# In-place low halves, seven load buffers, and input loads moved to ScalarE's queue in a two-layer graph kernel

## The chip, the cores and the metric

The kernel runs on all 8 cores of one Trainium2 chip. Each core computes its own 1250 of the 10,000 nodes. The metric is the device time of the slowest core in microseconds. Engines are named as in the profile: PE is TensorE (PEld its weight loads), DVE is VectorE, ACT is ScalarE, POOL is GpSimd, SP is SyncE, which here only starts transfers.

## What is computed

```python
# x: 10000 x 128, adj: 10000 x 10000, fp32
h = item_feat @ W_item.T + b_item
x = layernorm(x + relu(adj @ h + x @ W_user.T + b_user))
msg = x @ W + B
weights = where(adj < 1, exp(-2 * (1 / adj - 1) ** 2), 0)
out = layernorm(x + weights @ msg)
```

Every core needs all 10,000 rows of the message, so it computes the first layer for all nodes; the second layer is computed for its own 1250 nodes only. The adjacency is therefore read whole by every core, about 400 MB.

## The kernel before

The adjacency comes in **units**. A stream unit holds two tiles of up to 128 source rows by one block of 1024 destination nodes (128x2048 numbers, 1 MB); there are eight such blocks and a narrow ninth. An own unit holds one tile by the core's own 1250 nodes (0.64 MB). 436 units are visited in a fixed order, one own unit after about every five stream units.

For each unit x four steps run on four engines:

- SP starts the load of `raw[x % 4]` (L481).
- ACT copies it to the rounded type float32r, `high[x % 3]` (L605).
- DVE subtracts to get the rest, `low[x % 3]` (L768).
- PE multiplies three times into the same sums: high by the features' high half (L818), high by the features' low half (L822), low by the features' high half (L827). A stream unit is 4 matmuls of 512 columns in each of the three.

There are 4 raw buffers and 3 each of high and low. Before load x, SP waits for the subtraction of unit x-4 (`low_ready`, L479). ACT's copy of unit x waits for its load and for PE's products of unit x-3 (`multiplied`, L604).

The features h are made on the way, in 20 **groups** of 4 tiles: an item load of 256 KB into one of three buffers (L460, on SP's queue), a product on PE (`features`, L796), a bias addition on DVE (L630), and a high and a low half on ACT (L535) and DVE (L637). Item load o waits for the product of group o-3, and stands in SP's queue between raw loads, by the units given in `place_stages`. Loads of x, one per block, stand there too (L474). The bias `b_item_bc` is loaded from ACT's queue (L526); the first addition on DVE waits for it.

ACT and DVE also make the second layer's weights from own units (L582 to L598, L752, L763), and PE applies them (`apply`, L862). Each engine runs its work in the written order. Tiles whose weights are made early are stored to DRAM from POOL's queue and read back into raw buffers after the last unit (L491).

Of the kernel before, what the change touches and what calls it, by code (L numbers as in the profile page):

```python
# [9 lines left out]
class Plan:  # L10
# [108 lines left out]
    def place_stages(self):  # L119
# [59 lines left out]
        self.groups_first = sum(x < 6 for x, _ in order)  # L179
        for o in range(1, self.groups_first):  # L180
            for stage, x in dict(feat_bias=o - 1, feat_high=o, feat_low=o).items():
                put(stage, x, o)
        for o, (x, _) in enumerate(order[self.groups_first:], self.groups_first):
            for stage, d in dict(item_load=9, features=6, feat_bias=2, feat_high=1, feat_low=1).items():
                put(stage, max(x - d, 3 if stage == "item_load" else 0), o)
# [6 lines left out]
def two_graph_layers(nc, adj, x_t, item_t, w_item_t, w_user_t, w_msg, b_item, b_user, b_msg, out):  # L192
# [13 lines left out]
    RAW, HALVES, WBUFS, MSGS, ITEMS = 4, 3, 3, 16, 3  # L206
# [7 lines left out]
    with ctx:  # L214
# [8 lines left out]

        feat_high = sb("feat_high", [P, TILES, D], F32R)
        feat_low = sb("feat_low", [P, TILES, D], F32R)
        raw = [sb(f"raw{i}", [P, SLOT]) for i in range(RAW)]
        high = [sb(f"high{i}", [P, SLOT], F32R) for i in range(HALVES)]
        low = [sb(f"low{i}", [P, SLOT], F32R) for i in range(HALVES)]
# [224 lines left out]
        def _(sync):  # L453

            def load_items(o):
                if o >= ITEMS:
                    sync.wait_ge(feat_product, o - ITEMS + 1)
                cols = sum(TILE[t] for t in group(o))
                at = pl.TILE_AT[group(o)[0]]
                sync.dma_start(item[o % ITEMS][:, 0:cols], item_t[:, at:at + cols]).then_inc(items_loaded[o % ITEMS], 16)  # L460

            for x in range(UNITS):
                if x < pl.groups_first:
                    load_items(x)
                for o in pl.stage("item_load", x):
                    load_items(o)
                for b in pl.stage("x_load", x):
                    if b == LAST:
                        sync.wait_ge(feat_low_ready, GROUPS)
                        sync.dma_start(x_last, x_t[:, pl.BLOCK_AT[b]:pl.BLOCK_AT[b] + pl.WIDTH[b]]).then_inc(x_last_loaded, 16)  # L470
                    else:
                        if b > 0:
                            sync.wait_ge(y_ready, 2 * b)
                        sync.dma_start(x_blk[:, 0:WIDE], x_t[:, pl.BLOCK_AT[b]:pl.BLOCK_AT[b] + WIDE]).then_inc(x_loaded, 16)  # L474
                for _ in pl.stage("own_x_load", x):
                    sync.wait_ge(y_ready, 2 * LAST)
                    sync.dma_start(x_blk[:], x_t[:, pl.OTHERS:N]).then_inc(x_own_loaded, 16)
                if x >= RAW:
                    sync.wait_ge(low_ready, x - RAW + 1)  # L479
                rows, cols = area(x)  # L480
                sync.dma_start(raw[x % RAW][0:rows, 0:cols], adj_of(x)).then_inc(raw_loaded[x % RAW], 16)  # L481
# [3 lines left out]
            for k, t in enumerate(pl.STORED):  # L485
                i = load_of[t]
                if k >= RAW:
                    sync.wait_ge(applied, apply_of[pl.STORED[k - RAW]] + 1)
                else:
                    sync.wait_ge(low_ready, i - RAW + 1)  # L490
# [32 lines left out]
        def _(act):  # L523
            nc.scalar.preload_act_table_set("natural_log_exp_and_others")
            act.dma_start(w_item_sb[:], w_item_t).then_inc(w_item_loaded, 16)
            act.dma_start(b_item_bc[:], b_item.rearrange("(a d) -> a d", a=1).to_broadcast([P, D])).then_inc(b_item_loaded, 16)  # L526
# [13 lines left out]
            for x in range(pl.LAST_X):  # L540
                for o in pl.stage("feat_high", x):
                    feature_high_half(o)
# [412 lines left out]
```

## Time and profile before

| What | us |
|---|---|
| median of 3 runs (1487.04 to 1489.5) | 1488.99 |
| the profiled execution's own time | 1496.89 |
| its span on the slowest core (core 3) | 1494.6 |
| the other cores' spans | 1478.7 to 1494.6 |
| PE busy in the span | 1372.9 |
| DVE busy | 1143.6 |
| ACT busy | 1072.8 |

The times by row below are from that profiled execution; 2.3 us of it lie outside the span. PE's busy time includes modelled ends of pipelined matmuls, so 92% busy doesn't mean that no time is lost between them. The profile's DMA share is the mean busy share of the core's 16 transfer engines. "Waits" name the engine that ended an idle time, and rows called PEld tell when a weight load, and so the matmul behind it, stood still.

### The profile page before, as it was taken

Reading aid. Unit: us, or ns where it says so; the run is one execution under the profiler, and the core shown is the slowest. Engines: PE = TensorE matmul, PEld = TensorE weight load, DVE = VectorE, ACT = ScalarE, POOL = GpSimd, SP = SyncE. Lnnn points to the kernel's source line nnn. Section 1 sums busy time; section 2 is a strip of 40 time slices with the busy share of each in tenths; the row PEclk is TensorE's granted clock in tenths of the full one; section 3 lists DMA queues with packets and bytes.
Section 4 is the critical chain, followed back from the end, with each engine's and each line's share of the span. In section 5 each row is a group of like instructions: output and inputs, shape, how many; then the busy total and the mean of one; then the engine's idle time right before and its main releaser. Section 6 shows DMA issues by size and latency. Waiting matters only on the chain.

```text
span 1494.6 us, 14945 instructions; the slowest of 8 cores (1478.7 to 1494.6 us)
## 1 busy us (share of the span) xinstructions
PE 1372.9 (92%) x5920; PEld 1043.1 (70%) x5920; DVE 1143.6 (77%) x998; ACT 1072.8 (72%) x796; POOL 9.0 (1%) x22
## 2 busy tenths in 40 slices
PE   4659898999999999999999999999999999999987
PEld 4547666777777767776777677777776777677874
DVE  2437876977797788777888798878877898788763
ACT  2236765777777778778888788878777887788941
POOL 0000000000000000000000000000000000000000
PEclk9878999999999999999999999999999999999998
DMA  6558989899989999998999899989998989887763
GB/s 169 186 185 287 315 276 315 306 325 301 305 295 316 286 308 314 313 305 294 328 308 318 297 326 316 322 276 326 303 322 283 326 299 332 288 301 248 228 225 96
DMA packets 72168, 428.58 MB, mean 287 GB/s; under 512 B 8113, under 2 KB 10387, under 8 KB 33443
## 3 DMA queue, kind: packets, MB, share of 16 engines
q1 hardware_dynamic: 69171, 418.27, 83.6%
q0 software_dynamic: 2064, 9.04, 1.6%
q8 instruction: 46, 0.75, 0.2%
q10 hardware_dynamic: 864, 0.33, 0.2%
q14 instruction: 23, 0.19, 0.1%
HBM read 419.61 MB, written 8.00 MB: 286 GB/s over the span
## 4 chain that ended last, share of the span: by engine, by line
DMA 45%; DVE 21%; ACT 16%; PE 11%; issue 7%; SPq 0%; DVEq 0%; ACTq 0%
DMA raw<-adj 43%; DVE low L768 15%; ACT high L605 11%; PE second_own L862 2%; PE stream L818 2%; ACT weights L598 2%; PE stream L827 2%; PE stream L822 2%; DVE weights L763 2%; DVE weights L752 2%; DMA x_own<-item_t 1%; ACT weights L594 1%; ACT weights L590 1%; ACT weights L582 1%; PE both_own L862 1%
## 5 line engine op out<-in xcount | busy, mean ns | idle before, releaser
L768 DVE TENSOR_TENSOR low<-raw,high 128x2048 fp32r<-128x2048 f32 (+5 forms) x436 | 886.0, 2043 | 289.4 <-ACT high L605 288.4
L605 ACT ACTIVATE high<-raw 128x2048 fp32r<-128x2048 f32 (+5 forms) x436 | 742.4, 1713 | 345.4 <-DMA raw<-adj 329.7
L818 PE MATMUL stream<-high,feat_high 128*128 128x512 f32 (+5 forms) x1422 | 398.4, 402 | 55.8 <-ACT high L605 47.4
L827 PE MATMUL stream<-low,feat_high 128*128 128x512 f32 (+5 forms) x1422 | 384.5, 392 | 19.4 <-DVE low L768 18.7
L822 PE MATMUL stream<-high,feat_low 128*128 128x512 f32 (+5 forms) x1422 | 373.5, 385 | 0.0
L818 PEld LDWEIGHTS stream<-high,feat_high 128*128 128x128 f32 (+3 forms) x1422 | 257.3, 192 | 126.1 <-ACT high L605 77.8
L827 PEld LDWEIGHTS stream<-low,feat_high 128*128 128x128 f32 (+3 forms) x1422 | 255.7, 191 | 103.7 <-DVE low L768 58.3
L822 PEld LDWEIGHTS stream<-high,feat_low 128*128 128x128 f32 (+3 forms) x1422 | 263.9, 191 | 53.8
L862 PE MATMUL second_own<-weights,msg 128*128 128x512 f32 (+1 forms) x268 | 126.2, 593 | 0.0
L763 DVE SCALAR_TENSOR_TENSOR weights<-raw 128x1250 f32<-128x1250 f32 (+2 forms) x76 | 110.5, 1454 | 0.9 <-PE both_own L862 0.9
L598 ACT ACTIVATE weights<-weights 128x1250 f32<-128x1250 f32 (+2 forms) x79 | 97.5, 1235 | 1.0 <-DVE weights L763 0.7
L594 ACT ACTIVATE weights<-weights 128x1250 f32<-128x1250 f32 (+2 forms) x79 | 97.6, 1236 | 0.0
L862 PEld LDWEIGHTS second_own<-weights,msg 128*128 128x128 f32 (+1 forms) x268 | 47.0, 190 | 35.2 <-issue 32.0
L827 PE MATMUL first_own<-low,feat_high 128*128 128x512 f32 (+3 forms) x158 | 54.1, 424 | 17.1 <-DVE low L768 17.0
L752 DVE SCALAR_TENSOR_TENSOR weights<-weights 128x1250 f32<-128x1250 f32 (+2 forms) x40 | 58.1, 1453 | 0.0
L585 ACT ACTIVATE weights<-weights 128x1250 f32<-128x1250 f32 (+2 forms) x40 | 49.4, 1235 | 8.5 <-DVE weights L752 8.4
L818 PE MATMUL first_own<-high,feat_high 128*128 128x512 f32 (+3 forms) x158 | 52.6, 414 | 0.0
L822 PE MATMUL first_own<-high,feat_low 128*128 128x512 f32 (+3 forms) x158 | 50.2, 399 | 0.0
L590 ACT ACTIVATE weights<-weights 128x1250 f32<-128x1250 f32 (+2 forms) x39 | 48.1, 1235 | 0.0
L582 ACT ACTIVATE weights<-weights 128x1250 f32<-128x1250 f32 (+2 forms) x39 | 48.1, 1235 | 0.0
L862 PEld LDWEIGHTS both_own<-weights,msg 128*128 128x128 f32 (+1 forms) x134 | 25.5, 190 | 32.0 <-issue 32.0
L827 PEld LDWEIGHTS first_own<-low,feat_high 128*128 128x128 f32 (+3 forms) x158 | 23.6, 189 | 30.7 <-DVE low L768 28.8
(116 smaller groups left out, 549.9 us busy)
## 6 DMA issues: line engine op xcount, KB each, us to landing
raw<-adj SPq DMA_DIRECT2D x288, 1024.0 KB
raw<-adj SPq DMA_DIRECT2D x73, 625.0 KB
raw<-adj SPq DMA_DIRECT2D x24, 837.0 KB
raw<-adj SPq DMA_DIRECT2D x16, 896.0 KB
early_weights<-weights POOLq DMA_DIRECT2D x9, 625.0 KB, 9.4
raw<-early_weights SPq DMA_DIRECT2D x9, 625.0 KB
x_blk<-x_t SPq DMA_DIRECT2D x8, 512.0 KB, 7.7
raw<-adj SPq DMA_DIRECT2D x8, 512.0 KB
```

The source lines that it names most:

```text
L582: nc.scalar.activation(w, w, ACT.Exp, scale=-2.0).then_inc(weighted, 1)
L590: nc.scalar.activation(w, w, ACT.Square, bias=-1.0).then_inc(act_squared, 1)
L594: nc.scalar.activation(w, w, ACT.Exp, scale=-1.0).then_inc(inverted, 1)
L598: nc.scalar.activation(w, w, ACT.Ln, bias=TINY).then_inc(logged, 1)
L605: nc.scalar.activation(high[x % HALVES][0:rows, 0:cols], raw[x % RAW][0:rows, 0:cols], ACT.Copy).then_inc(high_ready, 1)
L752: nc.vector.scalar_tensor_tensor(w, w, 2.0, w, ALU.subtract, ALU.mult).then_inc(dve_squared, 1)
L763: nc.vector.scalar_tensor_tensor(w, r, 1.0, r, ALU.is_lt, ALU.mult).then_inc(masked, 1)
L768: nc.vector.tensor_tensor(low[x % HALVES][0:rows, 0:cols], raw[x % RAW][0:rows, 0:cols], f32(high[x % HALVES][0:rows, 0:cols]), ALU.subtra ...
L818: nc.tensor.matmul(acc, feat_high[0:rows, t, :], move_high[0:rows, i * wide_all + at:i * wide_all + at + wide], start=starts and i == 0, s ...
L822: nc.tensor.matmul(acc, feat_low[0:rows, t, :], move_high[0:rows, i * wide_all + at:i * wide_all + at + wide], start=False, stop=False, sk ...
L827: last = nc.tensor.matmul(acc, feat_high[0:rows, t, :], move_low[0:rows, i * wide_all + at:i * wide_all + at + wide], start=False, stop=st ...
L862: last = nc.tensor.matmul(sums_own(2, j), message(t), w[0:TILE[t], at:at + wide], start=i == 0 and j < 2, stop=i == TILES - 1, skip_group_ ...
```

## The change

The subtraction now writes its result over the raw unit: the low buffers are a second name for the memory of the raw buffers. The memory of the three low buffers goes to three more raw buffers, 7 in all. A raw buffer is now free when PE has multiplied its unit, so load x waits for `multiplied` of unit x-7 (before: `low_ready` of unit x-4).

Item and x loads leave SP's queue for ACT's, where they stand ahead of the copy of their unit. The first three item loads are started there ahead of `b_item_bc`. Two groups (before: three) are multiplied ahead of the first unit; the product of group 2 follows unit 0, and from group 3 on products come five units ahead of their use (before: six). Item loads 3 to 6 are placed at units 0 to 2 (before: all at unit 3).

```diff
@@ place_stages
-        self.groups_first = sum(x < 6 for x, _ in order)
...
+        self.groups_first = 2
+        for stage, x in dict(feat_bias=1, feat_high=2, feat_low=2).items():
+            put(stage, x, 1)
...
+            for stage, d in dict(item_load=9, features=5, feat_bias=2, feat_high=1, feat_low=1).items():
+                if stage != "item_load" or o >= 3:
+                    put(stage, max(x - d, 0), o)
@@ two_graph_layers
-    RAW, HALVES, WBUFS, MSGS, ITEMS = 4, 3, 3, 16, 3
+    RAW, HALVES, WBUFS, MSGS, ITEMS = 7, 3, 3, 16, 3
...
+        raw_at = -(-nc.sbuf_base // 32) * 32
+        raw = [sb(f"raw{i}", [P, SLOT]) for i in range(RAW)]
+        low = [nc.alloc_sbuf_tensor_at(f"low{i}", [P, SLOT], F32R, offset=raw_at + i * SLOT * 4) for i in range(RAW)]
...
-        low = [sb(f"low{i}", [P, SLOT], F32R) for i in range(HALVES)]
@@ sync
                 if x >= RAW:
-                    sync.wait_ge(low_ready, x - RAW + 1)
+                    sync.wait_ge(multiplied, x - RAW + 1)
...
-                    sync.wait_ge(low_ready, i - RAW + 1)
+                    sync.wait_ge(multiplied, i - RAW + 1)
@@ scalar
+            def load_items(o):
+                if o >= ITEMS:
+                    act.wait_ge(feat_product, o - ITEMS + 1)
...
+            def load_inputs(x):
+                for o in pl.stage("item_load", x):
+                    load_items(o)
+                for b in pl.stage("x_load", x):
...
             act.dma_start(w_item_sb[:], w_item_t).then_inc(w_item_loaded, 16)
+            for o in range(ITEMS):
+                load_items(o)
...
             for x in range(pl.LAST_X):
+                load_inputs(x)
@@ vector
-                    nc.vector.tensor_tensor(low[x % HALVES][0:rows, 0:cols], raw[x % RAW][0:rows, 0:cols],
+                    nc.vector.tensor_tensor(low[x % RAW][0:rows, 0:cols], raw[x % RAW][0:rows, 0:cols],
```

SP's queue at the start of the program, before. `y` and `x_own` are the memory of the item buffers.

```order
L460 DMA y<-item_t 128x512
L481 DMA raw<-adj 128x2048
L460 DMA y<-item_t 128x512
L481 DMA raw<-adj 128x2048
L460 DMA x_own<-item_t 128x512
L481 DMA raw<-adj 128x2048
L460 DMA y<-item_t 128x512 [waits feat_product] x2
L460 DMA x_own<-item_t 128x448 [waits feat_product]
L460 DMA y<-item_t 128x512 [waits feat_product]
L481 DMA raw<-adj 128x2048
L460 DMA y<-item_t 128x512 [waits feat_product]
L481 DMA raw<-adj 128x2048 [waits low_ready] x2
```

The same place after.

```order
L461 DMA raw<-adj 128x2048 x7
L461 DMA raw<-adj 128x2048 [waits multiplied] x3
L461 DMA raw<-adj 112x1250 [waits multiplied]
L461 DMA raw<-adj 128x2048 [waits multiplied] x6
L461 DMA raw<-adj 110x1250 [waits multiplied]
```

SP's queue holds raw loads only: seven go out without a wait, where three did, and no raw load stands behind an item load.

ACT's queue from its first load of a constant on, before.

```order
L525 DMA w_item_sb<-w_item_t 128x128
L526 DMA b_item_bc<-b_item 128x128
L527 DMA w_user_sb<-w_user_t 128x128
L528 DMA w_msg_sb<-w_msg 128x128
L529 DMA b_msg_bc<-b_msg 128x128
L530 DMA b_user_col<-b_user 128x1
L535 ACTIVATE feat_high<-feat 128x512 [waits feat_ready]
L605 ACTIVATE high<-raw 128x2048 [waits raw_loaded0]
L535 ACTIVATE feat_high<-feat 128x512 [waits feat_ready]
L605 ACTIVATE high<-raw 128x2048 [waits raw_loaded1]
```

Its queue after, from the bias load on; three item loads stand just ahead of the first row, and the other constants are left to that same place.

```order
L539 ACTIVATE feat_high<-feat 128x512 [waits feat_ready]
L510 DMA y<-item_t 128x512 [waits feat_product] x2
L610 ACTIVATE high<-raw 128x2048 [waits raw_loaded0]
L510 DMA x_own<-item_t 128x448 [waits feat_product]
L610 ACTIVATE high<-raw 128x2048 [waits raw_loaded1]
L510 DMA y<-item_t 128x512 [waits feat_product]
L539 ACTIVATE feat_high<-feat 128x512 [waits feat_ready]
L610 ACTIVATE high<-raw 128x2048 [waits raw_loaded2]
L539 ACTIVATE feat_high<-feat 128x512 [waits feat_ready]
L610 ACTIVATE high<-raw 128x2048 [waits multiplied,raw_loaded3]
L510 DMA y<-item_t 128x512 [waits feat_product]
L610 ACTIVATE high<-raw 128x2048 [waits multiplied,raw_loaded4]
```

Here ACT's copies of units 1, 2 and 4 stand behind a wait for a feature product on PE, which they did not before.

## Rows read from the trace of the kernel before

**Rows 1.** Page, busy time by engine, and transfer share in 40 slices
```profile
PE 1372.9 (92%) x5920; PEld 1043.1 (70%) x5920; DVE 1143.6 (77%) x998; ACT 1072.8 (72%) x796; POOL 9.0 (1%) x22
...
DMA  6558989899989999998999899989998989887763
```

**Rows 2.** Page, the chain that ended last, shares by line
```profile
DMA raw<-adj 43%; DVE low L768 15%; ACT high L605 11%; PE second_own L862 2%; PE stream L818 2%; ACT weights L598 2%; PE stream L827 2%; PE stream L822 2%; DVE weights L763 2%; DVE weights L752 2%; DMA x_own<-item_t 1%; ACT weights L594 1%; ACT weights L590 1%; ACT weights L582 1%; PE both_own L862 1%
```

**Rows 3.** SP's waits, whole span: total us, times, longest
```profile
SPq L481 <- DVE low L768: 1141.9, 411, 8.2
SPq L460 <- PE second_own L796: 70.1, 7, 17.0
SPq L460 <- PE spare L796: 45.5, 8, 13.1
```

**Rows 4.** Engine busy time by stretch; last: granted clock, DMA share, GB/s
```profile
50.00:100.00 50.00, 30.80 (x117) 24.64 (x116) 22.65 (x18) 16.86 (x13) 0.00 (x0) 0.76 0.49 169
...
400.00:1250.00 850.00, 824.50 (x3455) 618.06 (x3454) 701.71 (x564) 670.75 (x483) 3.77 (x7) 1.00 0.92 309
...
1350.00:1450.00 100.00, 93.33 (x538) 79.53 (x539) 80.42 (x116) 74.80 (x68) 1.59 (x3) 0.97 0.71 230
```

**Rows 5.** Waits of ACT and of PE's weight loads, 400 to 1250 us
```profile
ACT high L605 <- DMA raw<-adj: 175.6, 122, 4.5
...
PEld stream L827 <- DVE low L768: 35.7, 68, 1.0
...
PEld stream L818 <- ACT high L605: 20.6, 33, 1.2
PEld first_own L827 <- DVE low L768: 15.4, 28, 1.0
```

**Rows 6.** Timeline of the middle: start us, us, engine, line
```profile
498.43 1.92 ACT L605 ACTIVATE high<-raw 128x2048 fp32r<-128x2048 f32 x1 [0.50 <-DMA raw<-adj]
...
501.34 1.09 PE L818 MATMUL stream<-high,feat_high 128*128 128x512 f32 x4
...
502.26 1.07 PE L822 MATMUL stream<-high,feat_low 128*128 128x512 f32 x4
...
503.77 2.29 DVE L768 TENSOR_TENSOR low<-raw,high 128x2048 fp32r<-128x2048 f32 x1 [1.10 <-ACT high L605]
```

**Rows 7.** First and last of 35 ten-us windows with DMA share 0.95 or more
```profile
400.00:410.00 10.00, 9.66 (x45) 7.32 (x44) 8.66 (x14) 6.29 (x6) 0.00 (x0) 1.00 0.99 332
...
1240.00:1250.00 10.00, 9.84 (x43) 7.36 (x42) 7.84 (x5) 7.28 (x5) 0.00 (x0) 1.00 0.95 326
```

**Rows 8.** The start: transfers issued by 12.3 us, with us to landing
```profile
y<-item_t SPq DMA_DIRECT2D x3, 256.0 KB, 12.8
...
b_item_bc<-b_item ACTq DMA_DIRECT2D x1, 64.0 KB, 11.0
```

**Rows 9.** Timeline of the start: SP, PE, ACT
```profile
13.57 1.89 ACT L605 ACTIVATE high<-raw 128x2048 fp32r<-128x2048 f32 x1
...
28.87 1.05 PE L796 MATMUL second_own<-w_item_sb,y 128*128 128x128 f32 x8
...
29.95 0.33 SPq L460 DMA_DIRECT2D y<-item_t  x1
30.32 0.43 SPq L481 DMA_DIRECT2D raw<-adj  x1
...
45.40 2.08 PE L818 MATMUL stream<-high,feat_high 128*128 128x512 f32 x4 [4.55 <-ACT high L605]
```

**Rows 10.** ACT's copies (L605) up to two times: busy, count, clock, share, GB/s
```profile
0.00:119.40 119.40, 29.85 (x16) 0.84 0.59 187
0.00:188.10 188.10, 62.22 (x34) 0.88 0.71 230
```

**Rows 11.** Page, two DVE operations of one shape: from raw, and in place
```profile
L763 DVE SCALAR_TENSOR_TENSOR weights<-raw 128x1250 f32<-128x1250 f32 (+2 forms) x76 | 110.5, 1454 | 0.9 <-PE both_own L862 0.9
...
L752 DVE SCALAR_TENSOR_TENSOR weights<-weights 128x1250 f32<-128x1250 f32 (+2 forms) x40 | 58.1, 1453 | 0.0
```

More of the change, by code:

```diff
@@ L178, in place_stages @@
         self.groups = [g for _, g in order]
-        self.groups_first = sum(x < 6 for x, _ in order)
[L180 to L185, printed above, removed]
+        self.groups_first = 2
+        for stage, x in dict(feat_bias=1, feat_high=2, feat_low=2).items():
+            put(stage, x, 1)
+        for o, (x, _) in enumerate(order[2:], 2):
+            for stage, d in dict(item_load=9, features=5, feat_bias=2, feat_high=1, feat_low=1).items():
+                if stage != "item_load" or o >= 3:
+                    put(stage, max(x - d, 0), o)
         self.LAST_X = 1 + max(x for _, x in self.at)
@@ L222, in sem @@
             return ctx.enter_context(nc.semaphore(name))
+        raw_at = -(-nc.sbuf_base // 32) * 32
+        raw = [sb(f"raw{i}", [P, SLOT]) for i in range(RAW)]
+        low = [nc.alloc_sbuf_tensor_at(f"low{i}", [P, SLOT], F32R, offset=raw_at + i * SLOT * 4) for i in range(RAW)]
         feat_high = sb("feat_high", [P, TILES, D], F32R)
         feat_low = sb("feat_low", [P, TILES, D], F32R)
-        raw = [sb(f"raw{i}", [P, SLOT]) for i in range(RAW)]
         high = [sb(f"high{i}", [P, SLOT], F32R) for i in range(HALVES)]
-        low = [sb(f"low{i}", [P, SLOT], F32R) for i in range(HALVES)]
         weights = [sb(f"weights{i}", [P, OWN]) for i in range(WBUFS)]
@@ L453, in _ @@
         def _(sync):
[L455 to L460, printed above, removed]
-            for x in range(UNITS):
[L463 to L477, printed above, removed]
+            for x in range(UNITS):
                 if x >= RAW:
-                    sync.wait_ge(low_ready, x - RAW + 1)
+                    sync.wait_ge(multiplied, x - RAW + 1)
                 rows, cols = area(x)
@@ L524, in _ @@
             nc.scalar.preload_act_table_set("natural_log_exp_and_others")
+            def load_items(o):
+                if o >= ITEMS:
+                    act.wait_ge(feat_product, o - ITEMS + 1)
+                cols = sum(TILE[t] for t in group(o))
+                at = pl.TILE_AT[group(o)[0]]
+                act.dma_start(item[o % ITEMS][:, 0:cols], item_t[:, at:at + cols]).then_inc(items_loaded[o % ITEMS], 16)
+            def load_inputs(x):
+                for o in pl.stage("item_load", x):
+                    load_items(o)
+                for b in pl.stage("x_load", x):
+                    if b == LAST:
+                        act.wait_ge(feat_low_ready, GROUPS)
+                        act.dma_start(x_last, x_t[:, pl.BLOCK_AT[b]:pl.BLOCK_AT[b] + pl.WIDTH[b]]).then_inc(x_last_loaded, 16)
+                    else:
+                        if b > 0:
+                            act.wait_ge(y_ready, 2 * b)
+                        act.dma_start(x_blk[:, 0:WIDE], x_t[:, pl.BLOCK_AT[b]:pl.BLOCK_AT[b] + WIDE]).then_inc(x_loaded, 16)
+                for _ in pl.stage("own_x_load", x):
+                    act.wait_ge(y_ready, 2 * LAST)
+                    act.dma_start(x_blk[:], x_t[:, pl.OTHERS:N]).then_inc(x_own_loaded, 16)
             act.dma_start(w_item_sb[:], w_item_t).then_inc(w_item_loaded, 16)
+            for o in range(ITEMS):
+                load_items(o)
             act.dma_start(b_item_bc[:], b_item.rearrange("(a d) -> a d", a=1).to_broadcast([P, D])).then_inc(b_item_loaded, 16)
@@ L809, in _ @@
                     stops = x == (pl.last_own_unit if b is None else pl.block_end[b])
-                    move_high, move_low = high[x % HALVES], low[x % HALVES]
+                    move_high, move_low = high[x % HALVES], low[x % RAW]
                     pe.wait_ge(high_ready, x + 1)
```

## Prediction, made before the run

> **What bounds the kernel now.** I read the page first: in 40 slices the transfer engines are busy for eight or nine tenths through the middle and less at both ends [rows 1]. The chain that ended last says what the end hangs on: 43% of it is raw loads, 15% the subtraction on DVE, 11% the copy on ACT [rows 2]. That mix is a loop, not a saturated engine: a buffer comes free when its subtraction ends, the next load starts, lands, is copied, is subtracted. SP's own waits confirm it: 411 of 436 raw loads waited for a subtraction, 1141.9 us in all [rows 3]. So the number of buffers sets how early a load starts, and with it the pace.
>
> Then I looked at the stretches. From 400 to 1250 us the transfers run at 309 GB/s with a share of 0.92; from 1350 to 1450 us the share is 0.71 and PE is busy for 93.33 of 100 us [rows 4]. The middle is limited by loads, the last block by PE. In the middle ACT waits for raw units 122 times, 175.6 us, 1.44 us each; PE's weight loads stand still for high or low for 35.7 + 20.6 + 15.4 = 71.7 us, 8.4% of 850 us [rows 5]. That 8.4% is all that PE can win there.
>
> The start is a third regime. Item loads stand in SP's queue and wait for products on PE, 70.1 + 45.5 us in 15 waits [rows 3], and hold back the raw loads behind them: the fourth raw load goes out at 30.32 us, right behind item load 6 [rows 9]. From 50 to 100 us only 169 GB/s move, and PE's clock is granted at 0.76 on average, a mix of both levels [rows 4]. Counting copies, unit 16 begins at 119.4 us and unit 34 at 188.1 us [rows 10].
>
> **The change in the middle.** Before, load x starts when the subtraction of x-4 has ended. Now it starts when PE has multiplied x-7. The copy of x-4 may not begin before that same event, since high has three buffers. So load x starts no later than the copy of x-4 can begin: at least one copy and one subtraction earlier, 1.92 + 2.29 = 4.2 us [rows 6]. A wait of ACT for a raw unit was 1.44 us in the mean and 4.5 us at most [rows 5]; 4.2 us would cover nearly all of them if the transfers themselves were not slowed.
>
> What is late next is the transfer engines. In the 35 of 85 ten-microsecond windows of that stretch in which their share is 0.95 or more, the mean is 327 GB/s, the first with 332, the last with 326 [rows 7]. So the rate can go from 309 to 327 with full queues. I take 321, two thirds of the way: queues will be full nearly always, but all eight cores will ask for more at once, and PE, with only 8.4% to give, will hold buffers now and then. The stretch is 188.1 to 1350 us, 1162 us: 1162 x (1 - 309/321) = 43 us. Ends: 0 us, if the rate stays at 309, and 1162 x 0.084 = 98 us, if loads are never late and PE sets the pace.
>
> Writing in place costs nothing: a DVE operation of one shape takes 1454 ns from raw and 1453 ns in place [rows 11]. PE's slots grow no slower either; its 4 matmuls start 0.92 us after the 4 before [rows 6]. SP loses nothing but waits. ACT gets 25 or so issues of 0.33 us [rows 9], 8 to 10 us in all, hidden by its 28% of idle time [rows 1]; without that cover they would cost 10 us. The x loads wait for additions five units back in the order, which are long done. In the last block and behind it PE is the pace, so I take 0 there, with 3 us either way for the read-back loads that now start up to three ahead.
>
> **The change at the start.** Now the copies of units 1, 2, 4, 6, 9, 11 and 13 stand behind an item load that waits for a product PE makes after the unit just before. Each such unit is a closed chain: issue 0.33, copy 1.92, subtraction 2.29, PE's last four matmuls 1.1, in all 5.6 us [rows 6, 9]. Queued behind that wait on ACT are the copy itself, the feature halves and, through them, DVE and PE. Unit 0 takes 5.3 us, the seven locked units 39.3, five free ones about 3.0 each (3 x 0.92 and a small gap), the own unit 1.7 (1250 of 2048 columns), eight products 1.05 each [rows 9]: together 5.3 + 39.3 + 15 + 1.7 + 8.4 = 70 us from the first copy to the end of unit 13. If PE ran all of it at its lower clock (2.08 us for four matmuls after an idle stretch [rows 9]), its twelve matmuls would outlast the subtraction: a locked unit 0.33 + 1.92 + 3 x 2.08 = 8.5 us, 2.9 more, a free one 3 x 2.08, some 3.3 more, a product 1 more: near 120 us. I take 80, nearer to the full clock, because idle pieces are some 2 us long where the row at the lower level follows 4.55 us.
>
> The first copy comes later. Before, it began at 13.57 us [rows 9], as the first bias addition needs the bias, which landed 11.0 us after its issue [rows 8]. Now three item loads, 768 KB, stand ahead of the bias in ACT's queue, against seven raw loads in SP's. If items share evenly by rows with raw loads of 8 KB a row, 384 rows of each kind, 3.9 MB, must pass: 13 us at 300 GB/s, 23 us at 169 GB/s [rows 4]. If they pass untouched by SP's queue, 768 KB at 169 GB/s are 4.5 us. So the first copy falls between 18 and 37 us; I take 27.
>
> On that row stands the Trainium skill, "DMA: Bandwidth & Descriptors", section "Queues, rings and completion order": each transfer engine goes round the queue rows that have work, a packet of each in turn, so a second issuing queue buys a turn, not an engine. By it the late end, 37 us, holds, and the forecast would be 10 us slower. The trace leans its way: 64 KB of bias took 11.0 us, beside item loads that took 12.8 us [rows 8].
>
> Unit 13 then ends at 27 + 80 = 107 us, and unit 16 is copied about then, 12 us ahead of 119.4. From there item waits lie three units or more back, as far as the copies' own wait on PE, so PE sets the pace to unit 34: 15 stream units of 2.75 us, 3 own units of 1.7, some ten products of 1.05, together 57 us, say 62 with gaps, against 68.7 before [rows 10]. Gain 12 + 6 = 18 us. Ends: 18 + 70 gives 31 + 9 = 40 us; 37 + 120 gives a loss of 38 us, of which 7 come back by unit 34, so -31 us.
>
> **Sum.** 18 + 43 + 0 = 61 us off the profiled 1496.9, or 1436. The median of the runs shown lies 7.9 us below the profiled time, so I forecast 1428 us.
>
> **Rivals.**
>
> Transfers don't get faster. Eight cores reading at once could already be at the limit, and a deeper queue only makes loads land later. For it: some windows with a share over 0.95 move less than the mean. Against: the 327 GB/s mean. Only the start's gain remains: 1489 - 18 = 1471 us.
>
> PE becomes the bound. All of ACT's 175.6 us of waits go, transfers follow, and the middle gives 98 us: 1489 - 18 - 98 = 1373 us. For it: 4.2 us against 1.44 us. Against: 309 x 1.084 = 335 GB/s would be needed throughout, above the mean of the full windows. The Trainium skill, "HBM Reference", section "Specifications", states about 358 GB/s for each of two cores that stream together; by that the rate is there and this rival holds. The trace's full windows stay at 327 in the mean.
>
> Slower. ACT's lock at the start is worse than the old wait in SP's queue: the first copy at 37 us and PE at its lower clock put the end of unit 13 at 157 us, 31 us lost by unit 34, and if the middle gives nothing the time is 1520 us. It decides where unit 16 is copied later than about 126 us and the middle stays at 309 GB/s. For it: seven closed chains in 14 units, and [rows 4] show the clock falling in a stretch as broken. Against: raw units lie ready, which before they did not.
>
> Nothing: start and middle both near zero, 1489 us.
>
> **How the numbers follow.** Forecast 0.61, unmoved transfers 0.16, PE-bound 0.12, slower 0.07, nothing 0.04. The forecast's own range, from the start's and the middle's ends near the values taken, is 1400 to 1455 us. To hold 8 in 10 it must reach the first rival but not PE's bound or the loss: 1388 to 1478 us. About 0.2% is what a measurement can tell from no change here. Faster: 0.61 + 0.16 + 0.12 = 0.89, less 0.02 for a start that eats the first rival's gain, 0.87. Slower 0.08, within 0.2% 0.05.
>
> **What would show it.** Right: ACT's raw waits between 400 and 1250 us fall below half, the transfer share rises to 0.95 or more with some 320 GB/s, SP's waits name PE, and a fifth more units have been copied by 120 us. The start is wrong if the first copy is not between 18 and 37 us, or if ACT's waits for products don't show ahead of units 1 to 13. The middle is wrong if the share rises but the rate stays at 309 GB/s (then the first rival), or if PE's gaps vanish (then the second). A subtraction longer than 2.3 us would speak against the in-place price of zero.

## The result and the profile after

| | before | changed |
|---|---|---|
| median of the runs, us | 1488.01 (1483.99 to 1489.5) | 1443.62 (1429.29 to 1448.6) |
| the profiled execution's own time | 1496.89 | 1442.97 |
| its span on the slowest core | 1494.6 (core 3) | 1441.2 (core 7) |

The ratio is 0.969, with a 95% interval of 0.9618 to 0.9762. The forecast was 1428 us with a range of 1388 to 1478: the time lies inside, 16 us above the forecast.

The page of the changed kernel, busy time, transfer share in 40 slices, and the chain by line. Here L823, L827 and L832 are the three products, L610 the copy, L773 the subtraction.

```profile
PE 1338.6 (93%) x5920; PEld 1038.0 (72%) x5920; DVE 1141.2 (79%) x998; ACT 1074.9 (75%) x796; POOL 9.0 (1%) x22
...
DMA  8569999999999999999999999999999999997771
...
PE stream L832 16%; PE stream L823 16%; PE stream L827 16%; DMA raw<-adj 15%; PE second_own L867 8%; DVE low L773 3%; ACT high L610 3%; PE first_own L832 2%; PE both_own L867 2%; PE first_own L827 2%; PE first_own L823 2%; DMA b_item_bc<-b_item 2%; DVE weights L768 1%; PE stream L846 1%; PE spare L890 1%
```

Against [rows 1, 2]: the eights in the middle of the transfer row are gone, and the chain runs less through loads (43% before, 15% now) and mostly through the products, because a product now frees the buffer. SP's waits for a free buffer, over the whole span, all end with PE's products:

```profile
SPq L461 <- PE stream L832: 1060.3, 350, 31.0
SPq L461 <- PE both_own L832: 155.2, 79, 3.5
```

Mind what such a chain means: PE ends these waits, yet the next sections show that PE is not what sets the pace.

The same stretch of the changed kernel as in [rows 4, 5]: busy times with clock, share and GB/s for two cores, the slowest first and then core 3; then the waits of ACT and of PE's weight loads on the slowest; then ACT's on core 3.

```profile
400.00:1250.00 850.00, 832.68 (x3571) 644.64 (x3570) 719.65 (x558) 695.14 (x496) 3.76 (x7) 1.00 0.98 320
...
400.00:1250.00 850.00, 845.23 (x3668) 664.18 (x3667) 739.00 (x571) 714.38 (x513) 3.77 (x7) 1.00 0.97 327
```

```profile
ACT high L610 <- DMA raw<-adj: 113.4, 98, 4.1
ACT high L610 <- PE stream L832: 36.2, 35, 1.9
...
PEld stream L823 <- ACT high L610: 18.8, 20, 2.7
PEld stream L832 <- DVE low L773: 15.0, 27, 0.7
PEld first_own L832 <- DVE low L773: 4.2, 7, 0.7
```

```profile
ACT high L610 <- PE stream L832: 85.2, 84, 2.1
ACT high L610 <- DMA raw<-adj: 47.9, 52, 4.0
```

On the slowest core the share rose from 0.92 to 0.98 and the rate from 309 to 320 GB/s. ACT's waits for raw units fell from 175.6 to 113.4 us, PE's from 71.7 to 38.0 us. The transfer engines are busy nearly all the time, and ACT still waits for loads. On core 3, which ends 29 us earlier, ACT waits less for loads (47.9 us) than for products (85.2 us), so PE stands close behind.

The subtraction, now in place (shortest, median and longest in ns):

```profile
L773 DVE TENSOR_TENSOR low<-raw,high x436: 731/2285/2296, 31.3 to 1391.9; 128x2048 fp32r<-128x2048 f32 x97, 128x1250 fp32r<-128x1250 f32 x19, 128x1674 fp32r<-128x1674 f32 x11, 112x2048 fp32r<-112x2048 f32 x5
```

It takes no longer than the 2.29 us of [rows 6].

The start of the changed kernel: what moved in the first 29 us, and transfers issued in them with their us to landing; ACT's queue; and the copies counted to two times, as in [rows 8 to 10].

```profile
DMA packets 1783, 7.62 MB, mean 263 GB/s; under 512 B 182, under 2 KB 591, under 8 KB 975
...
y<-item_t ACTq DMA_DIRECT2D x4, 256.0 KB, 9.3
...
b_item_bc<-b_item ACTq DMA_DIRECT2D x1, 64.0 KB, 24.0
```

```profile
28.24 0.63 ACT L539 ACTIVATE feat_high<-feat 128x512 fp32r<-128x512 f32 x1 [26.21 <-DVE feat L635]
...
29.33 1.91 ACT L610 ACTIVATE high<-raw 128x2048 fp32r<-128x2048 f32 x1 [0.47 <-issue]
37.26 0.33 ACTq L510 DMA_DIRECT2D x_own<-item_t  x1
37.64 1.91 ACT L610 ACTIVATE high<-raw 128x2048 fp32r<-128x2048 f32 x1 [6.40 <-PE spare L801]
44.05 0.33 ACTq L510 DMA_DIRECT2D y<-item_t  x1
```

```profile
0.00:109.40 109.40, 29.78 (x16) 0.97 0.71 225
0.00:171.40 171.40, 62.03 (x34) 0.98 0.80 253
```

The bias lands 24.0 us after its issue in place of 11.0, the first copy begins at 29.33 in place of 13.57 us, and ACT's queue is shut behind PE before unit 1 for 6.40 us. Eight units up to unit 13 waited for a product in this way, not the seven that I had listed: unit 8 did too, for 2.62 us. Still, unit 16 is copied at 109.5 us (119.4 before) and unit 34 at 171.5 us (188.1 before).

### The profile page after: what moved, and what is told of

It reads as the page before. It is cut to its first block, busy times and chain, and to the rows that moved or that the text cites. A ratio compares the mean times of both kernels' runs of the same rounds, so it can differ in the third digit from the quotient of the medians.

```text
span 1441.2 us, 14945 instructions; the slowest of 8 cores (1401.3 to 1441.2 us)
## 1 busy us (share of the span) xinstructions
PE 1338.6 (93%) x5920; PEld 1038.0 (72%) x5920; DVE 1141.2 (79%) x998; ACT 1074.9 (75%) x796; POOL 9.0 (1%) x22
## 4 chain that ended last, share of the span: by engine, by line
PE 69%; DMA 17%; DVE 6%; ACT 4%; issue 3%; ACTq 0%; DVEq 0%
PE stream L832 16%; PE stream L823 16%; PE stream L827 16%; DMA raw<-adj 15%; PE second_own L867 8%; DVE low L773 3%; ACT high L610 3%; PE first_own L832 2%; PE both_own L867 2%; PE first_own L827 2%; PE first_own L823 2%; DMA b_item_bc<-b_item 2%; DVE weights L768 1%; PE stream L846 1%; PE spare L890 1%
## 5 line engine op out<-in xcount | busy, mean ns | idle before, releaser
L773 DVE TENSOR_TENSOR low<-raw,high 128x2048 fp32r<-128x2048 f32 (+5 forms) x436 | 883.9, 2042 | 221.5 <-ACT high L610 220.8
L610 ACT ACTIVATE high<-raw 128x2048 fp32r<-128x2048 f32 (+5 forms) x436 | 744.2, 1713 | 264.0 <-DMA raw<-adj 178.5
L823 PE MATMUL stream<-high,feat_high 128*128 128x512 f32 (+5 forms) x1422 | 390.4, 396 | 52.3 <-ACT high L610 50.6
L832 PE MATMUL stream<-low,feat_high 128*128 128x512 f32 (+5 forms) x1422 | 375.8, 386 | 14.2 <-DVE low L773 13.8
L827 PE MATMUL stream<-high,feat_low 128*128 128x512 f32 (+5 forms) x1422 | 369.9, 382 | 0.0
L823 PEld LDWEIGHTS stream<-high,feat_high 128*128 128x128 f32 (+3 forms) x1422 | 255.2, 189 | 113.7 <-ACT high L610 68.0
L832 PEld LDWEIGHTS stream<-low,feat_high 128*128 128x128 f32 (+3 forms) x1422 | 256.5, 189 | 85.1 <-DVE low L773 38.1
L827 PEld LDWEIGHTS stream<-high,feat_low 128*128 128x128 f32 (+3 forms) x1422 | 261.5, 190 | 52.5
L832 PE MATMUL first_own<-low,feat_high 128*128 128x512 f32 (+3 forms) x158 | 51.8, 409 | 8.6 <-DVE low L773 8.5
L823 PE MATMUL first_own<-high,feat_high 128*128 128x512 f32 (+3 forms) x158 | 52.4, 413 | 0.1
L827 PE MATMUL first_own<-high,feat_low 128*128 128x512 f32 (+3 forms) x158 | 50.1, 398 | 0.0
L539 ACT ACTIVATE feat_high<-feat 128x512 fp32r<-128x512 f32 (+1 forms) x20 | 12.3, 617 | 40.2 <-DVE feat L635 30.4
```

The source lines that it names most:

```text
L610: nc.scalar.activation(high[x % HALVES][0:rows, 0:cols], raw[x % RAW][0:rows, 0:cols], ACT.Copy).then_inc(high_ready, 1)
L773: nc.vector.tensor_tensor(low[x % RAW][0:rows, 0:cols], raw[x % RAW][0:rows, 0:cols], f32(high[x % HALVES][0:rows, 0:cols]), ALU.subtract) ...
L823: nc.tensor.matmul(acc, feat_high[0:rows, t, :], move_high[0:rows, i * wide_all + at:i * wide_all + at + wide], start=starts and i == 0, s ...
L827: nc.tensor.matmul(acc, feat_low[0:rows, t, :], move_high[0:rows, i * wide_all + at:i * wide_all + at + wide], start=False, stop=False, sk ...
L832: last = nc.tensor.matmul(acc, feat_high[0:rows, t, :], move_low[0:rows, i * wide_all + at:i * wide_all + at + wide], start=False, stop=st ...
```

## Experiments

Each run was set against the kernel before on its own chip. Times of one kernel differ between groups, by some 6 us for the kernel before and some 10 us for the changed one, so ratios are compared. Most rows rest on 4 runs, the moved loads alone on 10 and two products of three on 2. The two kernels that are not in the table, half loads and one core, ran once each.

| Kernel | ratio to before, 95% interval | median us |
|---|---|---|
| changed, second time | 0.9729 (0.9707 to 0.9751) | 1453.88 |
| changed, third time | 0.9714 (0.9672 to 0.9757) | 1451.99 |
| buffers alone | 0.9659 (0.9622 to 0.9696) | 1442.56 |
| buffers alone, again | 0.9652 (0.9628 to 0.9676) | 1441.84 |
| moved loads alone | 0.9988 (0.9972 to 1.0004) | 1491.28 |
| changed, 5 raw buffers | 0.9885 (0.9856 to 0.9915) | 1477.21 |
| changed, two products of three | 0.9718 (0.9654 to 0.9782) | 1452.41 |
| changed, bias first | 0.9631 (0.9579 to 0.9683) | 1440.57 |
| changed, bias first, item waits unlocked | 0.9529 (0.9504 to 0.9553) | 1424.08 |
| the same, raw loads held for the bias | 0.9542 (0.9511 to 0.9573) | 1425.6 |

**The buffers alone.** The kernel before with the in-place halves and 7 buffers:

```diff
-    RAW, HALVES, WBUFS, MSGS, ITEMS = 4, 3, 3, 16, 3
+    RAW, HALVES, WBUFS, MSGS, ITEMS = 7, 3, 3, 16, 3
...
-                    sync.wait_ge(low_ready, x - RAW + 1)
+                    sync.wait_ge(multiplied, x - RAW + 1)
...
-                    move_high, move_low = high[x % HALVES], low[x % HALVES]
+                    move_high, move_low = high[x % HALVES], low[x % RAW]
```

> The kernel before with the first part alone: low halves written over the raw unit, 7 raw buffers, loads released by the products of unit x-7; item and x loads stay in SP's queue and three groups stay ahead of unit 0. Theory (two separate gains: the buffers give the middle, the moved loads give the start): the start stays as it was (unit 34 copied near 185 us on the slowest core), the middle runs at 320 to 328 GB/s with a share of 0.97, time near 1460 us (1448 to 1472). Rival (the moved item loads carry the gain, since raw loads no longer stand behind waits): the middle stays near 309 GB/s and the time near 1488 us.

Measured: 0.9659, 1442.56 us, below the expected 1448 to 1472. On the slowest core, 400 to 1150 us (all later windows are this stretch):

```profile
400.00:1150.00 750.00, 738.21 (x3187) 578.15 (x3185) 643.33 (x503) 619.98 (x444) 3.24 (x6) 1.00 0.97 323
```

The start is as before (first copy at 13.31 us, unit 34 copied at 185.5 us) and the middle at least as fast as in the changed kernel. The buffers alone give the whole gain, so nothing is left for the moved loads.

**The moved loads alone.** The changed kernel with 4 raw and 3 separate low buffers:

```diff
-    RAW, HALVES, WBUFS, MSGS, ITEMS = 7, 3, 3, 16, 3
+    RAW, HALVES, WBUFS, MSGS, ITEMS = 4, 3, 3, 16, 3
...
-                    sync.wait_ge(multiplied, x - RAW + 1)
+                    sync.wait_ge(low_ready, x - RAW + 1)
```

> The second part alone: item and x loads in ACT's queue and two groups ahead of unit 0, with 4 raw and 3 separate low buffers, loads released by the subtraction of unit x-4. Theory: the middle stays at 309 GB/s and a share of 0.92; at the start unit 34 is copied some 10 to 15 us earlier than in the kernel before; time near 1474 us (1466 to 1482). Rival: near 1444 us, as the whole change.

Measured: 0.9988, no difference by its interval, against an expected 1466 to 1482. The middle is as expected:

```profile
400.00:1150.00 750.00, 725.97 (x3033) 543.02 (x3032) 616.02 (x478) 592.61 (x424) 3.23 (x6) 1.00 0.90 307
```

Both theories miss on the time. The start is earlier as expected: unit 34 is copied at 176.4 us on the slowest core, 188.1 before. But that gain doesn't reach the end.

**Five buffers.**

```diff
-    RAW, HALVES, WBUFS, MSGS, ITEMS = 7, 3, 3, 16, 3
+    RAW, HALVES, WBUFS, MSGS, ITEMS = 5, 3, 3, 16, 3
```

> The changed kernel with 5 raw buffers in place of 7; all else as changed. Theory (how early a load may start sets the pace of the middle): a load now starts two units later, after the products of unit x-5, when ACT may at best begin the copy of x-2; the share falls below 0.92, the rate below 309 GB/s, time 1500 to 1570 us. Rival (the pace is the transfer engines' own, buffers are enough with 5): within 1% of 1444 us.

Measured: 0.9885, about 1% faster than before, where the theory had it slower and the rival within 1% of the changed kernel.

```profile
400.00:1150.00 750.00, 731.11 (x3089) 555.32 (x3088) 624.13 (x483) 600.52 (x430) 3.23 (x6) 1.00 0.93 313
```

```profile
ACT high L610 <- DMA raw<-adj: 134.7, 112, 5.1
ACT high L610 <- PE stream L832: 12.2, 13, 1.9
```

The direction of the theory stands: fewer buffers, lower share (0.93 against 0.98) and rate. Its price was wrong, as I took ACT to be as far ahead of PE as its three high buffers allow. It is not: ACT waited for PE only 13 times in the stretch, and for loads 112 times. PE follows each subtraction closely, and the products of x-5 are mostly done before the subtraction of x-4: between 400 and 1150 us, three quarters or more of the raw loads start before that subtraction ends, 0.8 to 1.0 us before it in the mean of each core. That is why this kernel is faster than the one before.

**Two products of three.** The products of the data's high half with the features' low half are left out:

```diff
-                    for i, t in enumerate(tiles):
-                        for acc, at, wide in pieces(x):
-                            nc.tensor.matmul(acc, feat_low[0:rows, t, :], move_high[0:rows, i * wide_all + at:i * wide_all + at + wide],
-                                             start=False, stop=False, skip_group_check=b is None)
```

> The changed kernel without one of the three products of each unit (high half of the data by the low half of the features is left out), so a third of PE's work on units is gone; all transfers stay. Theory (the transfer engines bound the middle now): the rate from 400 to 1150 us stays at 320 to 330 GB/s, only the start and the last block get shorter, time 1395 to 1420 us. Rival (PE bounds the middle now): the rate rises to 340 GB/s or more, time below 1370 us.

Measured: 0.9718, 1452.41 us, above both.

```profile
400.00:1150.00 750.00, 595.02 (x2198) 399.97 (x2198) 628.97 (x485) 609.23 (x435) 3.24 (x6) 0.96 0.98 317
```

PE is busy for 595 us of the stretch in place of 738 in the run of the buffers alone, and the rate stays at 317 GB/s (317 to 323 on the eight cores). So PE doesn't bound the middle. That the start and the last block get shorter with less PE work, as I expected, is wrong: unit 34 is copied at 172.7 us on the slowest core (171.5 in the changed kernel). From unit 408, the one copied at 1350 us before the change, to the end it takes 149.3 us (142.3). PE now waits for subtractions (136 us in the stretch), and its granted clock, a mean of its two levels of 1.2 and 2.4 GHz, fell to 0.96 there and over the span to between 0.923 and 0.943 on the cores. Whether the clock is why the ends are no shorter was not tried.

**Half loads.** In the kernel of the moved loads alone, from unit 4 on only half of each unit's columns are moved; the rest of the buffer is old data, so this output is not the reference's.

```diff
-                sync.dma_start(raw[x % RAW][0:rows, 0:cols], adj_of(x)).then_inc(raw_loaded[x % RAW], 16)
+                part = cols // 2 if x >= RAW else cols
+                sync.dma_start(raw[x % RAW][0:rows, 0:part], adj_of(x)[:, 0:part]).then_inc(raw_loaded[x % RAW], 16)
```

> The kernel of the moved loads alone (4 raw buffers, separate low ones), in which every adjacency load from unit 4 on moves only the first half of its columns; the other half of the buffer keeps what an earlier unit left there, and ACT, DVE and PE work on whole units as before. It shows the pace of the three engines when transfers are out of the way. Theory (transfers bound the middle of the changed kernel, and PE stands close behind): about 1.08 times as many units between 400 and 1150 us as in the kernel with whole loads (260 against 241), time 1385 to 1410 us. Rival (an engine bounds the changed kernel already): 1430 us or more.

Measured: 1381.45 us, just below the expected range. In the stretch the slowest core copied 260 units (249 in the changed kernel, whose other cores copied 253 to 257; 241 before), with a share of 0.62; ACT's copies (L610) alone, with their busy time and count:

```profile
400.00:1150.00 750.00, 449.54 (x260) 1.00 0.62 171
```

That is the pace of the three engines, with PE busy in all of the 750 us: 4% above what the slowest core of the changed kernel reaches, 1 to 3% above the others. Transfers bound the changed kernel's middle, and PE stands close behind.

**One core.** The changed kernel started on core 0 only; the rows of the others are copies of its own.

```diff
-    r = run_bass_kernel_spmd(nc, in_maps, core_ids=list(range(CORES)))
-    return np.concatenate([r.results[core]["out"] for core in range(CORES)], axis=0)
+    r = run_bass_kernel_spmd(nc, in_maps[:1], core_ids=[0])
+    first = r.results[0]["out"]
+    return np.concatenate([first] * CORES, axis=0)
```

> The changed kernel started on one core only, with that core's own share of the work as before; the other seven cores do nothing and their rows of the output are copies. Theory (the rate in the middle is limited by what the cores share, since within a pair of cores one gains what the other loses): the rate from 400 to 1150 us rises to 333 to 345 GB/s, where the engines' own pace takes over, and the span falls to 1375 to 1395 us. Rival (the limit is the core's own 16 transfer engines): 320 to 328 GB/s with a share of 0.97, span 1400 to 1440 us.

Measured: 1372.84 us, span 1370.8 us, below the expected 1375 to 1395; the rate, 332 GB/s, a hair under the expected 333. The copies in the stretch, ACT's waits there, and the rate in 40 slices of the page:

```profile
400.00:1150.00 750.00, 449.50 (x260) 1.00 0.91 332
```

```profile
ACT high L610 <- PE stream L832: 113.1, 108, 2.4
ACT high L610 <- PE both_own L832: 1.7, 3, 0.6
ACT weights L603 <- DVE weights L768: 0.7, 2, 0.4
```

```profile
GB/s 299 218 207 353 319 390 393 334 311 343 325 356 308 319 358 341 326 292 372 333 325 329 357 317 338 310 335 334 352 315 318 357 332 334 285 328 239 243 228 35
```

Alone, ACT never waits for a raw unit in the middle: the same program, instruction for instruction, runs at the engines' pace of 260 units, and its transfers are not even full (0.91), with slices of up to 393 GB/s. With eight cores, the same chip gave the changed kernel 314 to 327 GB/s. So the limit of 314 to 329 GB/s in all runs with seven buffers and eight cores is not the core's own 16 transfer engines; it is something that the cores share.

**The bias first.**

```diff
             act.dma_start(w_item_sb[:], w_item_t).then_inc(w_item_loaded, 16)
+            act.dma_start(b_item_bc[:], b_item.rearrange("(a d) -> a d", a=1).to_broadcast([P, D])).then_inc(b_item_loaded, 16)
             for o in range(ITEMS):
                 load_items(o)
-            act.dma_start(b_item_bc[:], b_item.rearrange("(a d) -> a d", a=1).to_broadcast([P, D])).then_inc(b_item_loaded, 16)
```

> The changed kernel with the bias load ahead of the first three item loads in ACT's queue; nothing else. Theory (the late first copy, 29 us against 13 us before, comes from the bias behind 768 KB of items): the first copy begins at 12 to 17 us, unit 16 is copied 10 to 15 us earlier than in the changed kernel, the mean of the cores' spans falls by 8 to 15 us, the time near 1432 us (1420 to 1444). Rival (the raw loads beside it hold the bias up, wherever it stands): first copy after 22 us, time unchanged.

Measured: 0.9631 against 0.9729 for the changed kernel on that chip. Its transfers at the start, on the slowest core, with us to landing:

```profile
y<-item_t ACTq DMA_DIRECT2D x4, 256.0 KB, 14.3
...
b_item_bc<-b_item ACTq DMA_DIRECT2D x1, 64.0 KB, 10.1
```

The bias lands after 10.1 us in place of 24.0, so its late landing did come from the items ahead of it. But the first copy begins at 22.54 us, not at 12 to 17: now the items, loaded beside the raw loads, land last, and the second item load's product closes ACT's queue. The expected start failed. The time came out as expected, but by the start alone (unit 16 about 4 us earlier over the cores) it can't be explained. The paragraph on the slowest core comes back to that.

**Item waits unlocked.** On top of that, each item load from number 5 on (the first is number 0) stands at least three units behind the product that it waits for:

```diff
-            for stage, d in dict(item_load=9, features=5, feat_bias=2, feat_high=1, feat_low=1).items():
-                if stage != "item_load" or o >= 3:
-                    put(stage, max(x - d, 0), o)
+            made = {} if o == 2 else made
+            made[o] = 0 if o == 2 else max(x - 5, 0)
+            for stage, d in dict(features=5, feat_bias=2, feat_high=1, feat_low=1).items():
+                put(stage, max(x - d, 0), o)
+            if o >= 3:
+                put("item_load", max(x - 9, made[o - 3] + 3) if o >= 5 else 0, o)
```

> As the run with the bias first, and each item load from the fifth on stands at least three units behind the feature product that it waits for, so ACT's queue is not closed behind PE in units 1 to 13. Theory (the closed chains cost about 2 us each): no wait of ACT for a feature product of more than 1 us after unit 1, unit 16 copied by 75 to 85 us, the mean of the cores' spans 10 us or more below that run, time near 1422 us (1408 to 1436). Rival (early units can't gain, since transfers bound the rest): unit 16 earlier, time the same within 0.3%.

Measured: 0.9529, 1424.08 us, the fastest of all and below both kernels of this case (0.9729 for the changed one beside it). ACT's waits in its first 150 us:

```profile
ACT high L613 <- DMA raw<-adj: 25.0, 18, 3.9
ACT feat_high L542 <- DVE feat L638: 21.1, 6, 16.1
ACT high L613 <- PE second_own L804: 7.3, 4, 3.2
```

Beside that, the changed kernel's in the same window:

```profile
ACT feat_high L539 <- DVE feat L635: 30.4, 6, 26.2
ACT high L610 <- PE spare L801: 22.8, 5, 6.4
ACT feat_high L539 <- PE second_own L801: 9.8, 2, 4.9
ACT high L610 <- issue: 7.2, 2, 6.8
ACT weights L599 <- PE second_own L801: 4.9, 1, 4.9
...
ACT high L610 <- DMA raw<-adj: 1.4, 1, 1.4
```

The closed chains are all but gone: after unit 1, two waits for a product of 2.3 and 1.7 us are left, where I expected none over 1 us. Unit 16 is copied at 74.6 to 80.5 us on the cores, and the middle's state, waits for raw loads, begins in the start already. The median is 29.8 us below the changed kernel's in this group: 13.3 by the bias first, 16.5 by the unlocked waits. The mean of the cores' spans fell with it, by 17 us from the run with the bias first. Here a faster start did reach the slowest core, so the rival, within 0.3%, falls.

**Raw loads held for the bias.** On top of that, the first item load stands ahead of the bias, and SP holds raw loads from unit 1 on until the bias is there:

```diff
+                if x == 1:
+                    sync.wait_ge(b_item_loaded, 16)
```

> The kernel of the unlocked item loads, with the bias behind the first item load alone, and SP's queue holding the raw loads from unit 1 on until the bias has landed. Theory (the bias is late because its rows take turns with the rows of raw loads, 8 KB each): first copy at 9 to 14 us in place of 22 to 27, unit 34 some 8 to 12 us earlier, mean of the cores' spans lower by 5 to 10 us, time 1412 to 1422 us. Rival (loads held back cost what the copy gains): unit 34 where it was, time unchanged within 0.3%.

Measured: 0.9542, 1425.6 us. The first copy begins at 14.74 us on the slowest core, just outside the expected 9 to 14. It is not the bias itself that came sooner: it landed 9.7 us after its issue, with one item load ahead of it (10.1 us with none ahead, beside raw loads). The item loads did, 10.0 us after their issue in the median in place of 14.0. So the theory on the bias isn't shown. Unit 34 is copied where it was (144.5 to 151.1 us on the cores, 141.8 to 150.4 in the kernel without the hold), and the mean of the cores' spans stayed too (1406.9 and 1406.7 us). The rival was right on the time.

**Both on one chip again.** The buffers alone and the changed kernel:

> The buffers alone once more, beside the changed kernel on one chip. If the moved loads are worth what their earlier start shows, this is 10 us or more slower than the changed kernel. If what the start gains is lost again, the two are within 5 us of each other.

> The changed kernel beside the buffers alone on one chip: ratio to the kernel before 0.965 to 0.975.

> The changed kernel as it is, on the chip of this group, so that the others can be set against it: ratio to the kernel before 0.962 to 0.976, mean of the cores' spans some 10 us below that of the run with the buffers alone.

Measured: 0.9652 for the buffers alone, 0.9714 for the changed kernel beside them, 0.9729 for it in the other group: the moved loads as they stand give nothing on top, and here rather cost some 10 us (1440.6 to 1443.14 against 1444.97 to 1457.45 us). Neither of the two outcomes that I had named for this pair came. The mean of the cores' spans, expected some 10 us lower with the moved loads, was the same on this chip: 1430.2 against 1430.3 us. What differs is how far the slowest core lies above that mean, 20 us against 10. This is seen core by core in the profiled execution of the changed kernel's third time, spans with the mean clock:

```profile
core 0: 1412.7 us, clock 0.985
core 1: 1431.5 us, clock 0.984
core 2: 1450.4 us, clock 0.988
core 3: 1447.9 us, clock 0.989
core 4: 1455.7 us, clock 0.985
core 5: 1453.0 us, clock 0.986
core 6: 1426.6 us, clock 0.990
core 7: 1417.7 us, clock 0.990
```

Its cores 0 and 5 in the middle:

```profile
400.00:1150.00 750.00, 743.14 (x3226) 583.17 (x3224) 651.24 (x513) 626.55 (x452) 3.24 (x6) 1.00 0.98 327
...
400.00:1150.00 750.00, 728.34 (x3093) 557.38 (x3092) 626.99 (x486) 609.38 (x435) 3.23 (x6) 1.00 0.97 314
```

Cores 2 to 5 move 314 to 317 GB/s with full engines, the other four 324 to 327. The buffers alone gave 324 to 327 on all eight on this chip.

## Why the prediction was right, and where not

**What bounds the kernel: right.** The loop over the buffers was the bound, and freeing it moved the share to 0.98. The trace after and the buffers alone show it. Writing in place cost nothing, as I said: 2285 ns in the median, 2291 before.

**The middle: right in mechanism, its size not.** I took 321 GB/s; the slowest core ran at 320. For the time I took the stretch from the copy of unit 34 to 1350 us, where unit 408 was copied before the change. On the slowest core this stretch took 1162.2 us before and 1127.4 in the changed kernel: 34.8 us, not 43. With the buffers alone it took 1111.9 and 1106.5 us in their two profiled executions, a gain of 50.3 and 55.7 us. So 43 us are too little for the buffers by themselves and too much beside the moved loads. Of the ends of my range, PE's 8.4% stands as a bound: half loads copied 260 units against 241, 8% more. The loads do start earlier, as I said: in the changed kernel between 400 and 1150 us, load x starts 6.3 us before the subtraction of x-4 ends on the slowest core (5.3 to 6.0 on the others), where I had at least 4.2. But from its start to the copy of its unit it takes 13.8 us there (8.0 on the slowest core before), so the transfers use up most of the lead. The sentence that 4.2 us "would cover nearly all" of ACT's waits was qualified by the transfers, and rightly: 113.4 of 175.6 us remain, so the sign that I gave, "below half", failed on this core (core 3 has 47.9 us). The sign of a fifth more units by 120 us nearly held: 20 against 17 on the slowest cores.

**What is late next: half right.** Full transfers, yes; but I spoke of the transfer engines, and the one-core run shows that the core's engines could do more. The Trainium skill's "HBM Reference", section "Specifications (TRN2)", puts the share of a core at about 358 GB/s when both cores of a pair stream. No run here with eight cores came near it over the middle: 314 to 329 GB/s is what full queues moved with seven buffers. Whether the shared part is a pair's memory was not tried.

**The start: right as a sum of its own, wrong in the total.** First copy forecast at 27 us, measured 29.33; unit 16 at about 107 us, measured 109.5; unit 34 forecast at 170 us, measured 171.5. The bias landed 24.0 us after its issue, 13.0 later than before. My sum for even turns between rows of items and of raw loads, 3.9 MB, gives 15 us at the 263 GB/s that moved in the first 29 us; no turns at all would have given some 3 us. The rule of the Trainium skill, "DMA: Bandwidth & Descriptors", section "Queues, rings and completion order", by which a second queue buys a turn only, agrees with the trace in this. My late end of 37 us was not reached because I had worked it out at 169 GB/s.

**The sum: the step that failed.** It adds 18 us of the start to the 43 us of the middle as if neither touched the other. In the result's profiled execution, on the slowest core, the terms are 16.6, 34.8 and, behind unit 408, 2.0 us, in all 53.4. But the moved loads alone give 0.9988: the 11.7 us that they gain by unit 34 are followed by a stretch to unit 408 that takes 1168.0 us, 5.8 more than before. On top of the buffers they give nothing: the stretch takes 1127.4, 1138.4 and 1139.3 us in the three profiled executions of the changed kernel, 15 to 33 us more than with the buffers alone. That the time still fell into the range is in part luck: the buffers brought more than I took, and the moved loads took the surplus back.

**The size.** Forecast 61 us; the profiled executions differ by 53.9 us, the medians by 44.4 us. The first difference is 8.2 us too much in the middle and 1.4 in the start, less the 2.0 at the end. The second is that the profiled execution of before lay 8.9 us above the median of the result, and I took all gains from that one, while the changed kernel's lay 0.65 us below its own.

**The rivals.** Transfers that don't get faster (1471): excluded, 309 to 320 GB/s. PE as the bound (1373): excluded by two products of three, whose rate did not rise, and by half loads, which show the engines' pace at 260 units against 249. One core alone, where PE does set the pace, took 1372.84 us, the time that I had for this rival. Slower: the closed chains are there, but raw units lay ready: in the first 150 us ACT waited once for one, 1.4 us. Unit 16 came at 109.5 us, not behind 126.

**The slowest core.** Why a faster start is lost is not settled. What the spans show concerns neighbours, cores 2k and 2k+1. In the buffers-alone kernel they end apart, by 10 us or more in all 32 pairs of 8 runs, and the means of the pairs differ little (standard deviation 3.3 us). In 12 runs of the changed kernel, 10 of 48 pairs end within 6 us of each other; their mean span is 1442.0 us, that of the other 38 is 1424.8, with a correlation of -0.70 between distance and mean. The two unlocked kernels show the same: 8 of 32 pairs, 1419.4 against 1402.6 us. In the group of the bias first, 1 of 16 pairs ends so close, against 5 of 16 in the changed kernel on that chip, which goes with its 13.3 us.

The distance arises early. Unit 34 is copied some 12 to 14 us apart on neighbours before the change and with the buffers alone (175.3 and 187.5 us on cores 1 and 0 before), 1 to 11 us apart in the changed kernel (173.4 and 175.4 on cores 4 and 5 of its third time). So pairs that end in step are the slow ones, and with the moved loads on top of the buffers some pairs do. That going in step is itself the cause was not tried: no run sets one neighbour back on purpose. For the moved loads alone it explains nothing: none of their 40 pairs ends within 6 us, unit 34 is copied at 168 to 176 us on their cores (172 to 188 before), and by the end the gain is gone. That stays open.

## What to carry to other kernels

When a chain of waits runs through buffers, count from which event a buffer is free and how many units lie between; here 4, 5 and 7 buffers gave 308, 314 and 320 to 326 GB/s in the mean of the cores. Before adding a second gain to the first, measure each alone: here the start's gain and the buffers' did not add up, and what the start gained by unit 34 was gone by the end, on the mean of the cores as on the slowest. Judge by the slowest core: the same mean came with 10 and with 20 us above it. A wait put into an engine's queue should name work that is as far back as the engine's own lead; moving item loads three units behind their products was worth 16.5 us, while moving them to another queue alone was worth nothing.

## What I had not expected of the hardware

One core alone ran the changed kernel in 1372.84 us, 5% below its time with eight cores, with the same instructions and less busy transfer engines (0.91 against 0.98). The rate that full queues give is thus no property of a core: it was 314 to 329 GB/s beside seven others. And with a third of its unit products left out, PE's granted clock over the span went from between 0.986 and 0.993 on the cores to between 0.923 and 0.943, and the ends of the kernel did not get shorter.
